# Cross attention of a decoder: head scores taken two at a time over a block-diagonal context, values evacuated in halves

**Trace summary.** One profiled execution on the slowest core, in us unless ns is written; L12 is line 12 of the kernel. 1 busy time (PEld: TensorE's weight loads), 2 busy tenths in 40 slices (PEclk: granted clock), 3 DMA queues, 4 the chain that ended last, 5 costly groups with the idle time before them and its releaser, 6 DMA issues. The chain is left out here.

```text
span 4048.8 us, 109312 instructions
## 1 busy us (share of the span) xinstructions
PE 3845.5 (95%) x35786; PEld 3012.5 (74%) x35786; DVE 2922.8 (72%) x7397; ACT 2792.6 (69%) x6292; POOL 1902.7 (47%) x1726
## 2 busy tenths in 40 slices
PE   8999899999989999898999989999999989998999
PEld 6777687888756666675666677888888867776777
DVE  7888655555479999658999955776777767775665
ACT  5555455555579999747999965777777767774333
POOL 5555322222278888526777753333333321112444
PEclk9999899999989999999999999999999989999999
DMA  1000100000100000100000010000000000000000
GB/s 30 19 19 19 52 7 6 6 6 6 41 9 8 8 8 8 29 16 9 8 8 8 12 29 30 1 0 0 0 0 0 0 3 3 3 3 6 12 12 13
DMA packets 118477, 46.71 MB, mean 12 GB/s; under 512 B 92256, under 2 KB 117088, under 8 KB 117728
## 3 DMA queue, kind: packets, MB, share of 16 engines
q1 hardware_dynamic: 118368, 45.30, 4.3%
HBM read 24.36 MB, written 4.19 MB: 7 GB/s over the span
## 5 line engine op out<-in xcount | busy, mean ns | idle before, releaser
L1102 POOL TENSOR_TENSOR l_rc<-l_rc,l_rs 128x1024 f32<-128x1024 f32 x128 | 303.7, 2373 | 202.3 <-DVE l_rs L1294 193.0
L1169 ACT ACTIVATE l_prob<-l_prob,l_mx 128x128 f32<-128x128 f32 x1024 | 312.9, 393 | 0.0
L670 POOL TENSOR_TENSOR ca_prob<-ca_prob,ca_sm 128x1232 f32<-128x1232 f32 x64 | 144.0, 2250 | 299.3 <-DVE ca_sm L836 299.3
L1780 POOL TENSOR_TENSOR mb_steps<-w_upto,mb_dta 128x1024 f32<-128x1024 f32 x64 | 121.5, 1898 | 345.7 <-DVE mb_dta L2048 345.7
L1194 PE MATMUL l_qk_ps<-w_local,l_hT 128*128 128x512 f32 x512 | 249.1, 610 | 13.0 <-DVE l_rs L1294 11.2
L1096 POOL TENSOR_TENSOR l_prob<-l_prob,l_sm 128x1024 f32<-128x1024 f32 x128 | 243.0, 1898 | 20.5 <-DVE l_sm L1280 20.5
L1079 POOL TENSOR_TENSOR l_rc<-l_rc,l_ss 128x1024 f32<-128x1024 f32 x128 | 243.6, 1903 | 12.5 <-POOL l_rc L1102 4.5
L1939 PE MATMUL mb_x_ps<-w_wx,mb_xT 128*128 128x256 f32 x1024 | 237.2, 385 | 0.0
L382 ACT ACTIVATE la_ef<-la_feat,la_fbias 128x1024 f32<-128x1024 f32 x128 | 135.7, 1111 | 121.8 <-PE la_feat L441 121.8
L2507 POOL TENSOR_TENSOR mo_hid<-mo_hid,mo_gate 128x1024 f32<-128x1024 f32 x64 | 121.8, 1903 | 201.3 <-DVE mo_hid L2653 201.3
L346 POOL TENSOR_SCALAR la_ef<-la_ef,la_high,la_low 128x1024 f32<-128x1024 f32 x128 | 151.4, 1193 | 134.6 <-ACT la_ef L382 134.6
(11 more groups left out here) (349 smaller groups left out, 11860.7 us busy)
## 6 DMA issues: line engine op xcount, KB each, us to landing
la_xin<-in_x SPq DMA_DIRECT2D x64, 64.0 KB
la_xT<-in_x_T SPq DMA_DIRECT2D x64, 64.0 KB, 1.8
l_h<-lt_y SPq DMA_DIRECT2D x128, 32.0 KB
lt_quad<-lt_y SPq DMA_DIRECT2D x32, 128.0 KB
out_x<-k_x SPq DMA_DIRECT2D x64, 64.0 KB, 1.5
l_h<-lt_y SPq DMA_DIRECT2D x128, 31.8 KB
lt_quad<-lt_y SPq DMA_DIRECT2D x32, 127.0 KB
ca_ctxT<-in_ctx_T SPq DMA_DIRECT2D x128, 19.2 KB
```

The source lines that it names most:

```text
L1102: gp.tensor_tensor(wide(rc[l][:]), wide(rc[l][:]), wide(rs[l][:]), ALU.add).then_inc(*pool_sum.did("rot"))
L1169: ex = sc.activation(p[:, a, j], p[:, a, j], ACT.Exp, bias=mx[l][:, a, j:j + 1])
```

**Timings so far.**

| | before |
|---|---|
| time, median of 3 runs | 4045.31 us (4044.43 to 4045.65) |
| the profiled execution: its time, its span | 4050.56 us, 4048.8 us |
| mean granted TensorE clock | 0.983 of full |
| busy: TensorE, VectorE, ScalarE, GpSimd | 3845.5, 2922.8, 2792.6, 1902.7 us |
| the stage in steady work, 500 to 1080 us: TensorE busy | 576.28 of 580 us, clock 1.00 |
| the same stretch: VectorE, ScalarE, GpSimd busy | 328.27, 337.58, 162.14 us |

**Task.**

```python
x = x + attn(layernorm(x), ctx)
q, k, v = xn @ Wq, ctx @ Wk, ctx @ Wv          # 16 heads of 64
p = softmax(q_h @ k_h.T / sqrt(64))            # per head: 128 x 77
attn = concat_h(p @ v_h) @ Wo + bo
```

**Change tried.** The context, transposed, is stored twice in one tile of 128 x 154: on rows 0 to 63 in the first 77 columns and on rows 64 to 127 in the other 77, with zeros elsewhere, written once ahead of the stage. One matmul of 128 rows and 154 columns then gives the scores of both heads of a pair: 8 matmuls in place of 16. The heads lie in another order in the score tile (`place`), and `odd` goes. The values are signalled and copied to `oT` in two halves of 512 columns, and g waits for the first half ahead of its first matmul and for the second ahead of its fifth.

```diff
-        ctxT = both(m, "ctxT", [2 * CD, S])
+        ctxT = both(m, "ctxT", [2 * CD, 2 * S])
...
-        place = lambda a, j: HB * a + j if j < HB else 2 * HB + 2 * a + j - HB
+        place = lambda a, j: 2 * j + a
...
-                        sp.dma_start(ctxT[b.lane][0:CD], src).then_inc(t_in[b.lane], 16)
-                        sp.dma_start(ctxT[b.lane][CD:2 * CD], src).then_inc(t_in[b.lane], 16)
+                        sp.dma_start(ctxT[b.lane][0:CD, 0:S], src).then_inc(t_in[b.lane], 16)
+                        sp.dma_start(ctxT[b.lane][CD:2 * CD, S:2 * S], src).then_inc(t_in[b.lane], 16)
...
+                for l in (0, 1):
+                    gp.memset(ctxT[l][:], 0.0).then_inc(zeroed, 1)
...
-                        sc.wait_ge(*pe_out.at("o", b))
-                        sc.activation(oT[b.lane][:].rearrange("p j t -> p (j t)"), go_ps[:].rearrange("p j t -> p (j t)"),
-                                      ACT.Copy).then_inc(*act_out.did("oT"))
+                        for u in (0, 1):
+                            sc.wait_ge(*pe_out.at(f"o{u}", b))
+                            sc.activation(oT[b.lane][:, 4 * u:4 * u + 4].rearrange("p j t -> p (j t)"),
+                                          go_ps[:, 4 * u:4 * u + 4].rearrange("p j t -> p (j t)"), ACT.Copy
+                                          ).then_inc(*act_out.did(f"oT{u}"))
...
-                        mm.then_inc(*pe_out.did("o"))
+                            mm.then_inc(*pe_out.did(f"o{u}"))
...
-                        if at(OUT):
-                            te.wait_ge(*act_out.at("oT", at(OUT)))
                         for j in range(PAIRS):
+                            if j % 4 == 0 and at(OUT):
+                                te.wait_ge(*act_out.at(f"oT{j // 4}", at(OUT)))
...
-                        for i in range(PAIRS):
-                            for a, j in ((0, i), (1, (i + HB) % PAIRS)):
-                                rows, q = slice(CD * a, CD * a + CD), place(a, j)
-                                if (a, j) == (0, HB):
-                                    te.wait_ge(*pe_key.at("odd", b))
-                                mm = te.matmul(score_ps[:, q // HB, S * (q % HB):S * (q % HB) + S], gT[b.lane][rows, j],
-                                               ctxT[b.lane][rows], start=True, stop=True)
-                                if (a, j) == (1, PAIRS - 1):
-                                    mm.then_inc(*pe_key.did("odd"))
+                        for j in range(PAIRS):
+                            bank, col = 2 * j // HB, 2 * j % HB * S
+                            mm = te.matmul(score_ps[:, bank, col:col + 2 * S], gT[b.lane][:, j], ctxT[b.lane][:],
+                                           start=True, stop=True)
```

More of the change, by code:

```diff
@@ L616, in cross_attention @@
         act_prob = Stage(m.sem("act_prob"), "pT0 pT1")
-        act_out = Stage(m.sem("act_out"), "oT")
+        act_out = Stage(m.sem("act_out"), "oT0 oT1")
         pe_turn = Stage(m.sem("pe_turn"), "xnT")
-        pe_key = Stage(m.sem("pe_key"), "g odd s")
+        pe_key = Stage(m.sem("pe_key"), "g s")
         pe_prob = Stage(m.sem("pe_prob"), "pT0 pT1")
-        pe_out = Stage(m.sem("pe_out"), "o y")
+        pe_out = Stage(m.sem("pe_out"), "o0 o1 y")
         pool_norm = Stage(m.sem("pool_norm"), "xb")
@@ L624, in cross_attention @@
         NORM, TURN, KEY, SOFT, SUMS, PROB, OUT = range(7)
-        NZERO = 1
+        NZERO = 3
         one = lambda b: flat(g.x[:, bass.ds(b.index, 1), :])
-        place = lambda a, j: HB * a + j if j < HB else 2 * HB + 2 * a + j - HB
+        place = lambda a, j: 2 * j + a
         wide = lambda buf: buf[:, 0:2 * HB].rearrange("p (a h) s -> p a h s", a=2)
@@ L649, in step @@
                         src = d["ctx_512"][bass.ds(index, 1)].rearrange("b s c -> (b s) c")
-                        sp.wait_ge(*pe_out.at("o", b, ago=2))
+                        sp.wait_ge(*pe_out.at("o1", b, ago=2))
                         sp.dma_start(ctx[b.lane][:], src).then_inc(c_in[b.lane], 16)
@@ L695, in step @@
                     if b:
-                        sc.wait_ge(*pe_out.at("o", b))
-                        sc.activation(oT[b.lane][:].rearrange("p j t -> p (j t)"), go_ps[:].rearrange("p j t -> p (j t)"),
-                                      ACT.Copy).then_inc(*act_out.did("oT"))
+                        for u in (0, 1):
[3 more added lines that the diff above has]
+                                          ).then_inc(*act_out.did(f"oT{u}"))
                     b = at(PROB)
                     if b:
-                        sc.wait_ge(*pe_out.at("o", b, ago=2))
+                        sc.wait_ge(*pe_out.at("o1", b, ago=2))
                         heads(b, 0)
@@ L779, in step @@
                     if b:
-                        te.wait_ge(*act_out.at("oT", b))
+                        te.wait_ge(*act_out.at("oT1", b))
                         if at(TURN):
```

**Effect.** Change in run time: -0.26%.

| | before | after |
|---|---|---|
| time, median of 9 runs each | 4044.51 us (4043.26 to 4045.89) | 4034.25 us (4032.78 to 4035.32) |
| ratio, after over before | | 0.9974, 95% interval 0.9964 to 0.9984 |
| the profiled execution: time, span | 4050.56, 4048.8 us | 4034.52, 4032.8 us |
| TensorE busy from 500 to 1080 us | 576.28 of 580 us | 578.83 of 580 us |

The kernel became faster by 10.3 us, 0.26%. The execution of before that was profiled took 6 us more than the median, so the difference of the spans, 16.0 us, is too large, and the medians are the ones to compare.

The account below looks back on a forecast made before the run. The prediction took TensorE as the bound: scores +0.31 us and the wait before g -0.23 us make +0.08 us a turn, times 64 turns +5 us, giving 4049 us, 8 in 10 between 4036 and 4060.

Parts of the forecast that it names:

- the most weight on no difference: Whole kernel: a time within 0.2% of before had chance 0.47, faster by over 0.2% 0.20, slower 0.33.
- That TensorE bounds the stage: Steady work: TensorE is busy 576.28 of 580 us, so only what shortens or lengthens its own order counts.
- The wait, called 0.23 us a turn: Between the transpose of xn and g: 0.35 us where some 0.12 should do, so 0.23 us less a turn.
- The reason for it: Copy to oT ends at 785.67, g starts at 785.82; with the first half copied during the second's multiplying, g waits for nothing.
- The scores, called +0.31 us a turn: Score matmuls on TensorE: 16 wide instructions take about 2.25 us where 32 short ones took 1.94, 0.31 us more a turn.
- an instruction of 154 columns at 141 ns: Wide score matmul: its time placed between 118 ns for 128 columns and 232 ns for 256.
- its 2.25 us: Scores of one turn after the change: 16 instructions of 154 columns at 141 ns each, about 2.25 us.
- That the short instructions ran on two halves of the rows side by side: Old scores, 77 columns at 61 ns each: they gained something from two halves of the rows, which the wide ones lose.

**Why the prediction was wrong.**

The kernel took 4034.25 us, 0.26% less than before. The forecast was 4049 us, within 4036 to 4060, with the most weight on no difference: scores 0.31 us a turn dearer, a wait of 0.23 us a turn gone, 64 turns. These terms add up to some 4050 us. Both mechanisms were there. Both sizes were off, and both towards too slow a kernel, and one mechanism was left out: what it costs TensorE to switch between matmuls of different shapes.

- **Main cause.** The kernel is faster because ScalarE copies the first half of the values while TensorE still multiplies the second. With the halves alone, the scores untouched, the kernel took 4027.55 us against 4044.49, 16.9 us less. With the wide scores alone it took 4054.76, 10.3 us more. The wide scores are a loss that the halves pay for.
- **That TensorE bounds the stage held.** It was busy for 578.83 of 580 us after the change, and the differences of its own order carry over to the time: a turn took 9.39 us with the halves alone, 9.55 after and 9.71 or 9.65 before.
- **The wait, called 0.23 us a turn, was mis-sized.** It was read off the gap between the transpose of xn and g alone, in one turn. But the wait also spoils the start of what stands behind it: g itself took 1.86 us behind the wait and 1.79 without. In two turns of before the two pieces shrink by 0.31 and 0.25 us, and 16.9 / 64 = 0.26 us a turn is what the halves alone measured, 2 us more in all than the forecast's 14.7.
- **The reason for it held, and the split wait is idle.** The copy of all the values took 1.02 us from their end, and TensorE could have started g sooner; the copy of the second half takes 0.60. With g waiting for both halves ahead of its first matmul the kernel took 4027.29 us, the same as with the wait split (4027.55).
- **The scores, called +0.31 us a turn, are the step that failed.** They measured 10.3 / 64 = 0.16. The forecast put an instruction of 154 columns at 141 ns, between 118 for 128 columns and 232 for 256, and both ends were read too high. The 118 is the output's 1.88 us over 16, and 0.09 us of that was not output at all: it is the switch from matmuls of 128 rows to those of 64, which the old scores brought with them. With the wide scores the output takes 1.79 us, 112 ns an instruction. The 232 is busy time; from start to start 256 columns took 221. The wide instructions themselves follow one another every 131 ns, 2.10 us for 16. The piece still takes 2.19, because a second switch, to the values, adds 0.09; the forecast had no term for it, and this made up for part of the price that was too high. That its 2.25 us came within 0.06 is thus in part luck. So the scores rose by 0.25, not 0.31, and the output gave back 0.09 that the forecast had left out: 0.25 - 0.09 = 0.16.
- **That the short instructions ran on two halves of the rows side by side held, and by far.** The same 77 columns over all 128 rows, 32 instructions, took 3.62 us in place of 1.94, and the kernel 4132.12 us. The expectation written for that run, 70 ns or more each and 4036 to 4042 us, named the right cause and missed its size.

Both errors were small for each turn, but at 64 turns 0.03 and 0.15 us are 2 and 10 us of the 16 between the sum and the measured time. Of the rest, 1 us is that the forecast started from 4045.31 us, where nine runs of before gave 4044.51, and 3.7 us is what the whole change gave beyond the sum of its two parts. In the profiled executions 2.4 us of that lie in the fill of the pipeline ahead of the first output, 33.2 us after against 35.6 before, where the kernel after had the full clock (1.00) from 478 to 498 us and the one before 0.83; why is open.

On the switch the Trainium skill, "TensorEngine Tiling (Array Packing)", section "Tiling Modes", Key Properties, says: "Changing tiling mode (not just tile) drains the TensorE". The traces agree: scores of 64 rows behind an output of 128 rows start load and matmul together, scores of 128 rows load 0.11 us ahead, with 154 columns and with 77 alike, and the difference in the output's piece is 0.09 us.

**What to carry to other kernels.**

Where one engine is busy for 99% of a stage, a consumer's copy can still hold it up for a few tenths of a microsecond in each turn; give the copy its first piece before the producer has ended, and look for the wait at the first instruction behind it too. When a piece of work is timed from start to start, its last part belongs to whatever follows: take a unit price from a piece that is followed by its own kind, or from starts inside the piece, and never from busy time. A change of two parts is to be timed in its parts: here one part alone is 6.7 us faster than both.

**What the runs showed of the hardware.**

All of this at the full clock and with 128 columns of weights. Over 128 rows a float32 instruction of 128 columns took 112 ns, and 32 of 77 columns took 3.62 us, 113 each, which holds a switch of 0.09 us. Then it rises: 154 columns took 131 ns and 256 took 221. A case of one column stands in the trace of before (timeline of the weight loads):

```profile
3000.01 0.53 PEld L1929 LDWEIGHTS mb_out_ps<-k_ones,mb_uq 128*128 128x128 f32 x4
3000.46 0.52 PEld L1939 LDWEIGHTS mb_x_ps<-w_wx,mb_xT 128*128 128x128 f32 x3
```

The four loads for matmuls of one column take 0.45 us up to the next, 112 ns each. So for 1, 77 and 128 columns the time is the same, and the columns are not what is paid for. Over 64 rows, two side by side, 77 columns took 61 ns for each instruction, switch included. That the load of the weights sets the lower limit is argued from this and not shown: no run paired fewer columns of weights with few columns. The Trainium skill, "TensorE: Matmul & The Clock Gate", section "LDWEIGHTS (loading the stationary operand)", gives a load as columns / 1.2 ns whatever the number of rows; an estimate by that page is 107 ns for 128 columns. The traces agree with it roughly in the time from one load to the next, 112 ns, and not in the duration that they record for a single load, 192 ns in the median.

A switch between matmul shapes cost 0.09 us in two places: from 128 x 128 weights to 64 x 128 (output to scores), and from the wide scores to the values with weights of 77 x 64. In both the next weight load did not run ahead of its matmul, as it did by 0.11 us from the output to the wide scores.

ScalarE's copy of 128 x 512 took 597 ns and that of 128 x 1024 took 1.02 us, so two halves cost it 0.17 us a turn more than one whole, and it had room: 352.19 us busy of 580 in the kernel after.

A wait can be booked as "issue": with the values copied whole the load of g's weights stood idle for up to 0.3 us a turn, in 41 of 55 turns under that name and in 14 under ScalarE's copy, and it vanished when the copy ended earlier.
